# Second-layer expert biases: from a TensorE product to VectorE copies in the product banks

## The edit

The transposes of the router's weights, their copies and the bias products are gone, with the two sums of L998. A transfer brings all eight rows of `b2`, broadcast to 128 partitions, into a tile whose first use is over. Before product m (for m from 1 to 15, but for m = 8) VectorE copies the bias of its expert into the PSUM bank that the product will use, and TensorE adds onto it (`start=False`). The first expert's bias goes into the first running sum of the first half by two fused operations, and for m = 8 into its bank like the others: only m = 0 has no copy. The copy for m = 1 stands right behind the last maxima; the first addition stands ahead of the last normalisation; for the others the copy for m + 2 stands right behind the addition of m. The second router's last part stands behind the addition of m = 4 and its copy, where it stood ahead of that addition.

```diff
-        b2_sb = sb("b2_sb", [NE, D], F32)
+        b2_bc = adj_sb[:, 0:HT, :].bitcast(F32).rearrange("p t (a d) -> p (t a) d", d=D)
...
+                    if u == 1:
+                        sp.wait_ge(maskb_ready, HT)
+                        sp.dma_start(adj_sb[:, 0:HT, :].bitcast(F32).rearrange("p t n -> p (t n)"),
+                                     b2.rearrange("e d -> (e d)").partition_broadcast(P)).then_inc(in_b2, 16)
...
-            pool.dma_start(b2_sb[:], b2).then_inc(in_router, 16)
...
-            def transpose_weights(half):
...
-            def output_bias(half):
...
                 if c == 0:
                     pe.wait_ge(in_w2[e], 16)
-                    if m >= 2:
-                        pe.wait_ge(y_used, m - 1)
+                    if m == 0:
+                        pe.wait_ge(nmaxT_ready, len(maxima_of))
+                        pe.wait_ge(s_used, NU * NS_U)
+                    else:
+                        pe.wait_ge(y_seeded, m)
...
-                                     w2_sb[:, e, c, :], start=(c == 0 and t == 0), stop=(c == FC - 1 and t == HT - 1),
+                                     w2_sb[:, e, c, :], start=(m == 0 and c == 0 and t == 0), stop=(c == FC - 1 and t == HT - 1),
...
-                if n == 7:
-                    transpose_weights(0)
-                if n == 9:
-                    output_bias(0)
...
-                if n == 27:
-                    transpose_weights(1)
-                if n == 29:
-                    output_bias(1)
...
-            pe.wait_ge(y_used, LAST - 1)
+            pe.wait_ge(y_seeded, LAST)
...
-                if n == 7:
-                    from_misc(wexpT_done, wexpT[:, 0, :], wexpT_ready, 0, NE)
...
-                if n == 27:
-                    from_misc(wexpT_done, wexpT[:, 1, :], wexpT_ready, 1, NE)
...
+            def start_sum():
+                dve.wait_ge(in_b2, 16)
+                dve.wait_ge(wexp_ready, 1)
+                for t in range(HT):
+                    last = dve.scalar_tensor_tensor(out=acc[:, 1, t, :], in0=b2_bc[:, 0, :], scalar=wexp[:, t, 0:1],
+                                                    in1=x2[:, t, :], op0=ALU.mult, op1=ALU.add)
+                last.then_inc(acc0_ready, 1)
+
+            def seed_bias(m):
+                e = m % NE
+                if m == 1:
+                    dve.wait_ge(in_b2, 16)
+                if m == LAST:
+                    dve.wait_ge(o_ready, NU)
+                    for k in range(HT):
+                        last = dve.tensor_copy(product(m, k), b2_bc[:, e, :])
+                else:
+                    last = dve.tensor_copy(bank[S_BANK[m % 2]][:, 0:TOK].rearrange("p (t d) -> p t d", t=HT),
+                                           b2_bc[:, e, :].unsqueeze(1).broadcast_to([P, HT, D]))
+                last.then_inc(y_seeded, 1)
...
+            seed_bias(1)
             normalise(1)
...
             normalise(2)
+            start_sum()
+            expert_in(NXE_RING)
+            add_expert(0)
+            seed_bias(2)
             normalise(3)
-            expert_in(NXE_RING)
-            start_sum(0)
-            for m in range(NHALF * NE):
-                if 0 < m < NHALF * NE - NXE_RING:
+            for m in range(1, NHALF * NE):
+                if m < NHALF * NE - NXE_RING:
                     expert_in(m + NXE_RING)
+                add_expert(m)
+                if m + 2 <= LAST:
+                    seed_bias(m + 2)
                 if m == 4:
                     router_b(1)
-                add_expert(m)
...
-                if m == 6:
-                    start_sum(1)
```

More of the change, by code:

```diff
@@ L155, in gnn_ffn_kernel @@
         wexp = sb("wexp", [P, NT, NE], F32)
-        wexpT = sb("wexpT", [NE, NHALF, TOK], F32)
         w1_part = sb("w1_part", [P, NE, PARTS, F], F32R)
@@ L173, in gnn_ffn_kernel @@
             sem(n) for n in ("qhi_ready", "va_const_ready", "expert_no_ready", "warm_ready"))
+        in_b2, y_seeded = sem("in_b2"), sem("y_seeded")
         in_adj_late, in_bias_bc = sem("in_adj_late"), sem("in_bias_bc")
@@ L196, in gnn_ffn_kernel @@
             sem(n) for n in ("vw_ready", "rvw_ready", "xn2_ready", "xn2T_done", "xn2T_ready"))
-        logits_done, gap_ready, egap_ready, wexp_ready, wexpT_done, wexpT_ready, b2_done, acc0_ready, logits_used = (
-            sem(n) for n in ("logits_done", "gap_ready", "egap_ready", "wexp_ready", "wexpT_done", "wexpT_ready", "b2_done", "acc0_ready", "logits_used"))
+        logits_done, gap_ready, egap_ready, wexp_ready, acc0_ready, logits_used = (
+            sem(n) for n in ("logits_done", "gap_ready", "egap_ready", "wexp_ready", "acc0_ready", "logits_used"))
         last_done, last_added = sem("last_done"), sem("last_added")
@@ L532, in route @@
             def route(half):
-                pe.wait_ge(in_router, 32)
+                pe.wait_ge(in_router, 16)
                 misc_free()
@@ L573, in expert_out @@
                 e, c, m = n % HALF_E // FC, n % FC, n // FC
-                if n < FC:
-                    pe.wait_ge(s_used, NU * NS_U)
                 if c == 0:
                     pe.wait_ge(in_w2[e], 16)
-                    if m >= 2:
-                        pe.wait_ge(y_used, m - 1)
+                    if m == 0:
[3 more added lines that the diff above has]
+                        pe.wait_ge(y_seeded, m)
                 pe.wait_ge(hid_ready, n + 1)
@@ L709, in _ @@
                     last = pe.matmul(bank[LAST_BANK[t]][:, 0:P], hid[:, n % NH_RING, t * P:(t + 1) * P],
-                                     w2_sb[:, NE - 1, c, :], start=(c == 0), stop=(c == FC - 1))
+                                     w2_sb[:, NE - 1, c, :], start=False, stop=(c == FC - 1), skip_group_check=True)
                 last.then_inc(last_done, 1)
@@ L993, in router_b @@
                 dve.tensor_tensor(wexp[:, ts, :], wfirst[:, ts, :], wsecond[:, ts, :], ALU.add).then_inc(wexp_ready, 1)
[L995 to L1000, removed]
             def expert_in(m):
@@ L1021, in add_expert @@
                     dve.wait_ge(wexp_ready, half + 1)
+                    if half == 0:
+                        dve.wait_ge(acc0_ready, 1)
                 if m < LAST:
@@ L1028, in add_expert @@
                     last = dve.scalar_tensor_tensor(out=acc[:, e % 2, t, :], in0=product(m, k),
-                                                    scalar=wexp[:, t, e:e + 1], in1=acc[:, 1 - e % 2, t, :],
+                                                    scalar=wexp[:, t, e:e + 1],
+                                                    in1=x2[:, t, :] if m == NE else acc[:, 1 - e % 2, t, :],
                                                     op0=ALU.mult, op1=ALU.add)
```

## What the kernel has to compute

```python
x = x + gnn(layernorm(x), h_neigh, adj, ...)          # 8 heads, masked softmax
xt = layernorm(x)
logits = xt @ Wr + br
top_p, top_idx = top_k(softmax(logits), 2)
weights = top_p / top_p.sum(-1)
xe = norm(xt)[None] * ln_g[:, None] + ln_b[:, None]
h = gelu(einsum('end,edh->enh', xe, W1) + b1[:, None])
y = einsum('enh,ehd->end', h, W2) + b2[:, None]       # all eight experts
out = sum over the two chosen experts of weight * y
return x + out
```

## Where the time went without the edit

| what | value |
|---|---|
| median of 3 runs | 115.94 us (115.83 to 116.28) |
| the profiled execution, its own time | 116.45 us |
| its span in the profile | 114.6 us |
| busy TensorE, VectorE, ScalarE, GpSimd | 107.6, 74.9, 74.1, 29.1 us |
| weight loads of TensorE (overlap its products) | 88.4 us |
| busy in 60 to 110 us: TensorE / VectorE | 49.90 / 31.03 of 50 us |
| transposes of weights (L545), bias products (L552) | 4 and 8 instructions, mean 272 and 296 ns |
| first sums (L998) | 2 instructions, mean 424 ns |
| idle time of VectorE behind the last maxima, before L927 | 1.36 us |
| share of the longest chain: TensorE / VectorE | 83% / 6% |

### Profiler output for the unedited kernel

The page is one execution under the profiler, slowest core; times in us unless marked ns, Lnnn a source line. Parts: engine busy times, 40 slices in busy tenths (PEclk is TensorE's granted clock), DMA queues, the critical chain, the costliest instruction groups (busy, mean ns, idle before and its releaser), DMA issues.

```text
span 114.6 us, 2414 instructions
## 1 busy us (share of the span) xinstructions
PE 107.6 (94%) x836; PEld 88.4 (77%) x836; DVE 74.9 (65%) x260; ACT 74.1 (65%) x157; POOL 29.1 (25%) x42
## 2 busy tenths in 40 slices
PE   5867999799999999999999999999999999999991
PEld 2434757467666667767799999999899999999991
DVE  5887799884376793258959577959966455662231
ACT  1437999575799588586897576556446565655630
POOL 5438970373041240040235047202000000000000
PEclk9999999976999999999999999999999999999999
DMA  2888893500500230600000000000000100000001
GB/s 45 230 285 215 176 373 137 170 21 23 163 3 0 84 108 0 181 5 6 0 0 0 0 6 3 0 0 0 6 0 3 46 6 0 0 0 0 0 6 46
DMA packets 8953, 6.71 MB, mean 59 GB/s; under 512 B 1046, under 2 KB 7374, under 8 KB 8942
## 3 DMA queue, kind: packets, MB, share of 16 engines
q1 hardware_dynamic: 7838, 5.96, 16.6%
q0 software_dynamic: 160, 0.14, 1.7%
q10 hardware_dynamic: 944, 0.46, 1.4%
HBM read 6.20 MB, written 0.26 MB: 56 GB/s over the span
## 4 chain that ended last, share of the span: by engine, by line
PE 83%; DVE 6%; DMA 3%; ACT 2%; issue 1%; SPq 1%; POOL 1%; DVEq 0%; ACTq 0%
PE bank L582 23%; PE bank L568 8%; PE bank L440 7%; PE bank L570 7%; PE bank L569 7%; PE bank L477 6%; PE bank L480 6%; PE bank L495 6%; DMA cols<-in_L_gnn_E_dram 3%; DVE junk L909 3%; PE bank L419 2%; PE bank L709 2%; PE bank L552 1%; PE bank L380 1%; PE bank L395 1%
## 5 line engine op out<-in xcount | busy, mean ns | idle before, releaser
L817 ACT ACTIVATE PT<-bank,cols 128x256 f32<-128x256 f32 x64 | 30.1, 476 | 19.0 <-PE bank L570 19.0
L582 PE MATMUL bank<-w_sb,PT 128*128 128x128 f32 x240 | 36.5, 275 | 0.0
L582 PEld LDWEIGHTS bank<-w_sb,PT 128*128 128x128 f32 x240 | 31.8, 191 | 0.0
L909 DVE CUSTOM_DVE_ANT_0 junk<-bank,maskb 128x512 bf16<-128x512 f32 x32 | 21.7, 690 | 7.0 <-PE bank L440 6.9
L568 PE MATMUL bank<-xe_part,w_part 128*128 128x256 f32 x64 | 23.3, 364 | 0.0
L768 ACT ACTIVATE PT<-bank 128x512 f32<-128x512 f32 x32 | 18.1, 595 | 4.5 <-PE bank L480 4.0
L1028 DVE SCALAR_TENSOR_TENSOR acc<-bank,wexp,acc 128x128 f32<-128x128 f32 x32 | 9.8, 345 | 14.8 <-PE bank L582 14.0
L480 PE MATMUL bank<-QA,KA 66*128 66x256 f32 x64 | 19.0, 390 | 0.0
L570 PE MATMUL bank<-xe_part,w_part 128*128 128x256 f32 x64 | 18.0, 282 | 0.0
L569 PE MATMUL bank<-xe_part,w_part 128*128 128x256 f32 x64 | 18.0, 282 | 0.0
L322 POOL TENSOR_TENSOR w_part<-w_sb,w_part 128x512 fp32r<-128x512 f32 x8 | 10.3, 1293 | 21.8 <-ACT w_part L776 21.8
(11 more groups left out here) (139 smaller groups left out, 135.4 us busy)
## 6 DMA issues: line engine op xcount, KB each, us to landing
w_sb<-in_L_ffn_W_dram SPq DMA_DIRECT2D x16, 256.0 KB, 5.1
adj_sb<-in_adj_dram SPq DMA_DIRECT2D x2, 512.0 KB, 5.6
hn_sb<-in_L_gnn_h_neigh_dram ACTq DMA_DIRECT2D x1, 256.0 KB, 3.9
x_sb<-in_x_dram SPq DMA_DIRECT2D x1, 128.0 KB, 3.1
x_sb<-in_x_dram ACTq DMA_DIRECT2D x1, 128.0 KB, 4.0
out_dram<-acc SPq DMA_DIRECT2D x1, 128.0 KB, 1.8
out_dram<-acc SPq DMA_DIRECT2D x2, 64.0 KB, 1.5
bv_bc<-in_L_gnn_bv_dram POOLq DMA_DIRECT2D x1, 64.0 KB, 4.1
```

Source lines behind the costliest of these rows:

```text
L582: last = pe.matmul(bank[S_BANK[m % 2]][:, t * P:(t + 1) * P], hid[:, n % NH_RING, t * P:(t + 1) * P], w2_sb[:, e, c, :], start=(c == 0 and ...
L817: act.activation(hid[:, n % NH_RING, :], bank[X_BANK[(NU * NX_U + n) % len(X_BANK)]][:, 0:TOK], ACT.Gelu, bias=cols[:, C_B1 + n % HALF_E:C ...
L909: dve.tensor_tensor_reduce(out=junk[:, n % 2, :], in0=bank[S_BANK[n % 2]][:], in1=maskb[:, unit[u][0] * HT + t, :], scale=1.0, scalar=-3e3 ...
```

## Forecast, written ahead of the run

TensorE was taken to set the time from 60 to 110 us. 115.94 us less 2.4 us of removed work gives 113.5; the forecast was 113.6 us, range 113.0 to 114.6.

## Measured

Change in run time: -2.5%.

The changed kernel took 113.09 us (median of 4 runs, 112.83 to 113.26), the kernel before 115.88 us beside it (115.59 to 116.28). The ratio is 0.9754, with a 95% interval from 0.9718 to 0.9791: 2.8 us or 2.5% faster. The profiled execution took 113.22 us, with a span of 111.3 us.

What follows compares the result with a forecast made beforehand.

Steps and rivals of the forecast that it cites:

- the six steps: Expert stage, TensorE: two groups of three steps, 1.04 and 1.36 us above plain ones, together 2.4 us saved.
- one copy: VectorE, expert stage: each 128x256 bias copy takes 0.42 us, judged from the addition of the same size.
- fourteen copies: VectorE, expert stage: fourteen bias copies, the last in two parts, some 6 us in all.
- the terms of the forecast: VectorE's added work: some 6 us of copies, less 0.85 us for the two first sums.
- new waits: TensorE waiting for VectorE in the expert stage: 0 to 0.8 us allowed.
- the two tightest places: VectorE's second-half normalised rows, with 0.8 us of room, and the stretch around m = 6 and 7, a few tenths left.
- The normalised rows of the second half: Done at 72.96 us, read at 73.79: 0.8 us of room, of which one copy takes 0.4.
- Around m = 6 and 7: VectorE stretch where second router, inputs and copies crowd, with a few tenths of a us left.
- The strongest way to the other side: VectorE falls behind each product; TensorE waits out fourteen copies, 5.9 us against 2.4 saved, near 119.4 us; chance of slower 0.03.

Runs made afterwards that it cites:

- the first four experiments: Changed kernel with removed work put back, 115.06 us; without copies, 113.66; kernel before with only the work taken out, 113.94; changed kernel, copies but the first twice, 114.02.
- the last experiment: Changed kernel with the second router's last part put back ahead of the addition of m = 4: 114.03 us, ratio 0.9882.

## Afterwards

### Why the prediction was right in direction and size, and what it missed

The main cause is shown: TensorE sets the time of the expert stage, and twelve of its instructions (four transposes of the router's weights, eight small products with the biases) left its list. The stage, from the third step of the experts (n = 2) to the last products, became 2.44 us shorter (53.32 to 50.88 us). When only these twelve were put back into the changed kernel, on ready data, so that they waited for nothing, the stage grew by 2.11 us (to 52.99) and the time rose from 113.09 to 115.06 us. Of the 0.33 us left, 0.27 us is the longer step of the second half's transposes (1.28 us before, 1.01 us when put back on ready data): in the kernel before they had waited 0.29 us for the router's weights.

- The forecast compared the six steps that held the twelve instructions, from the start of one hidden product to the next, with plain steps of 0.80 us, got 2.4 us in the trace of before, and called all of it critical. That holds: the six steps became 2.38 us shorter and the stage 2.44 us.
- It put one copy at 0.42 us and held that the copies ride in VectorE's idle time. That holds: a copy took 0.43 us, and without the copies the stage lasted 50.90 us against 50.88 with them. It counted fourteen copies, the last in two parts; there are fifteen, as the product m = 8 has one too. VectorE's busy time grew by 4.0 us, where the terms of the forecast make some 5.
- It allowed 0 to 0.8 us for new waits, and its middle, 113.6 us, held 0.1 us of them. None came: from n = 24 on every step takes 0.80 us.
- It named the two tightest places. The normalised rows of the second half were to have about 0.4 us left and had 0.44. Around m = 6 and 7 it saw a few tenths, and the copy for m = 7 was done 0.28 us ahead of its product. About 0.2 us of that could be used, since in three kernels in which TensorE did wait for VectorE the product began 0.10 us behind the end of what it waited for. With fourteen of the copies made twice, the step of m = 7 became 0.70 us longer, and no other did.
- It didn't price the moved part of the second router. With that part alone put back ahead of the addition of m = 4, TensorE waited for the copy for m = 6, the step became 0.98 us longer, and the time was 114.03 us. With the work removed in the old order and no copies, the step at the same place was 0.55 us longer, and the stage became only 1.67 us shorter than before. So the removal makes the gain, and this part of the new order keeps it.
- The sum started from 115.94 us as if every execution had the same head, and here the clock of TensorE makes a difference. In the profiled execution of before the granted clock was 0.61 and 0.54 in the windows from 24 to 28 us, near the lower of its two levels (1.2 of 2.4 GHz), which cost 1.4 us there against the execution of after. The 2.8 us between the medians hold about 0.35 us more than the stage's 2.44. This is not clear of noise: the 95% interval of the ratio stands for 2.4 to 3.3 us. Of the kernel before, nine executions with a mean clock of 1.00, measured later beside the first four experiments, have a median of 115.54 us, 2.45 above the 113.09 us of after, whose four executions all had 1.00; six more, beside the last experiment, have 115.66, which is 2.57 above. That the 0.35 us come from the clock of the executions first measured is argued only, since their clocks aren't recorded.

The strongest way to the other side, that TensorE waits out every copy (119.4 us), needs the copies to stand on TensorE's path each time. Even with all but the first made twice they did so once.

### What to carry to other kernels

When one engine is busy without a gap, price a change by the steps of that engine with and without the work, start to start: the sum of six steps gave 2.4 us and 2.44 came. Work moved to an engine with idle time is free only as far as the tightest due time on its list, so look there, not at its mean load: here VectorE had 19 of 50 us idle before the change, and with the copies in place 0.28 us of room at the tightest one. And look at what stands ahead of the moved work on its new engine, since a routine of 1.7 us whose result was not needed at once was worth about 1 us in the wrong place.

### What the runs showed of the hardware that was not expected

- The granted clock fell between 24 and 28 us in some executions and not in others of the same kernel: without the copies, two of four had a mean clock of 0.985 and took 1.03 us longer (medians 114.17 and 113.14 us). Of the traces of before, of after and of the four kernels with the work put back, without copies, in the old order and with copies twice, the three with the fall had their first product of queries and keys at 11.09 to 11.24 us, the three without at 11.61 to 11.78; the trace with the router's part ahead had it at 11.51 and no fall. An earlier head so went with a later start of the experts (56.93 to 57.14 us against 55.87 to 56.25 for step n = 2). What TensorE did just ahead of the fall does not tell the two apart: from 20 to 24 us it was busy for 3.14 of 4 us in before and 3.33 without the copies, both with the fall, and for 3.35 in after and 3.36 in the old order without the work, both without it. The Trainium skill (TensorE: Matmul & The Clock Gate, section What's actually happening) says of the clock's rise after a kernel's start that its moment varies between runs of one kernel. What varies in these runs is whether a fall comes at all. Whether the change has a part in it is open: the mean clock was 0.985 in none of its four executions, in five of twenty of the kernel before, and in three of eighteen of the three changed kernels that keep the copies (with the work put back, with copies twice, with the router's part ahead).
- Two copies back to back start 0.34 us apart (78.40 and 78.74 us in the kernel with copies made twice), though the profile gives each 0.42 to 0.43 us.
- In the two kernels in which TensorE waited at m = 6 (the old order without the work, and the router's part put back) the 34 steps behind took 0.8065 us each instead of 0.800; in the kernel that waited at m = 7 (copies twice) they took 0.800 ((107.73 - 83.73) / 30). The cause is open.
